# A graph network's edge stage: buffers filled by ScalarE and added to by indirect reads, and type look-ups four chunks at once

**Profile.** How to read it: one execution, slowest core, us unless ns; L and a number is a source line. 1 busy time by engine, 2 the same in 40 slices (tenths; PEclk the granted TensorE clock), 3 DMA queues, 4 the chain that set the end, 5 groups by cost and what they waited for, 6 DMA issues and landing times.

```text
span 2709.2 us, 63833 instructions
## 1 busy us (share of the span) xinstructions
PE 1420.0 (52%) x27550; PEld 1321.8 (49%) x27550; DVE 1799.9 (66%) x2216; ACT 555.8 (21%) x1027; POOL 966.0 (36%) x926
## 2 busy tenths in 40 slices
PE   2118999320023242324232423248977759999499
PEld 2118999320013231323231323247867758999388
DVE  8769998650256575657565656583269999997532
ACT  0003333110022232222222222231000003333100
POOL 0470000027777777777777777200000000000000
PEclk9978999655555555555555555559975558999799
DMA  2018100032355665566565655746757740000376
GB/s 56 11 29 343 58 0 0 0 98 88 111 166 177 223 202 175 181 219 206 170 201 199 212 164 189 220 179 260 280 197 275 276 156 2 1 0 0 148 267 242
DMA packets 118799, 405.11 MB, mean 150 GB/s; under 512 B 35606, under 2 KB 40286, under 8 KB 108584
## 3 DMA queue, kind: packets, MB, share of 16 engines
q1 hardware_dynamic: 54760, 203.57, 20.4%
q10 hardware_dynamic: 31824, 118.44, 12.2%
q0 software_dynamic: 32112, 81.68, 10.7%
HBM read 281.28 MB, written 122.32 MB: 149 GB/s over the span
## 4 chain that ended last, share of the span: by engine, by line
POOL 31%; PE 26%; DVE 21%; issue 14%; DMA 6%; DVEq 2%; ACT 1%; POOLq 0%; SPq 0%; ACTq 0%
POOL LO L490 16%; POOL STR L490 7%; PE bank L843 6%; PE bank L854 6%; POOL AGG L490 6%; PE bank L902 5%; PE bank L997 5%; DVE HW L1251 4%; DVE rT L1641 2%; DMA STR<-p_tab,idxA 2%; DVE LO L1172 2%; DMA p_flat<-STR 1%; DVE c L1078 1%; DVE HM L1627 1%; POOL srcE L477 1%
## 5 line engine op out<-in xcount | busy, mean ns | idle before, releaser
L490 POOL DMA_INDIRECT LO<-p_tab,idxA x416 | 424.6, 1021 | 501.5 <-DMA p_tab<-STR 375.1
L1503 DVE TENSOR_TENSOR STR<-STR,bank 128x4096 f32<-128x4096 f32 x25 | 110.5, 4421 | 347.2 <-DMA STR<-p_flat,rowI 347.1
L854 PE MATMUL bank<-TB,STR 128*128 128x128 f32 x2600 | 340.1, 282 | 0.9 <-issue 0.9
L854 PEld LDWEIGHTS bank<-TB,STR 128*128 128x128 f32 x2600 | 307.5, 193 | 1.1 <-issue 1.1
L927 PE MATMUL bank<-HW,LO 128*128 128x50 f16 x3328 | 153.5, 216 | 279.8 <-DVE HW L1537 274.7
L927 PEld LDWEIGHTS bank<-HW,LO 128*128 128x128 f16 x3328 | 141.1, 118 | 287.4 <-issue 200.6
L602 ACT COPY STR<-bank 128x400 f32<-128x400 f32 x416 | 184.4, 495 | 341.4 <-PE bank L843 341.4
L1246 DVE TENSOR_TENSOR LO<-loP,iotaR 128x2048 f16<-128x2048 f16 x208 | 252.1, 1212 | 0.0
L954 PE MATMUL bank<-ident,wS 128*128 128x128 f32 x13 | 6.1, 471 | 462.8 <-DVEq L1521 462.8
L843 PE MATMUL bank<-HW,LO 128*128 128x50 f16 x6656 | 216.0, 187 | 56.5 <-DVE HW L1251 29.0
L490 POOL DMA_INDIRECT STR<-p_tab,idxA x208 | 218.4, 1050 | 63.4 <-issue 63.4
(11 more groups left out here) (219 smaller groups left out, 2538.5 us busy)
## 6 DMA issues: line engine op xcount, KB each, us to landing
X<-tl_dram ACTq DMA_DIRECT2D x104, 512.0 KB
STR<-lo_dram SPq DMA_DIRECT2D x104, 512.0 KB, 4.4
strips<-rT ACTq DMA_DIRECT2D x104, 400.0 KB
STR<-strips SPq DMA_DIRECT2D x13, 3200.0 KB, 10.4
STR<-strips SPq DMA_DIRECT2D x26, 1600.0 KB, 6.7
p_flat<-LO SPq DMA_DIRECT2D x1, 26112.0 KB, 70.4
p_flat<-LO SPq DMA_DIRECT2D x26, 512.0 KB, 3.9
strips<-STR ACTq DMA_DIRECT2D x7, 1600.0 KB, 7.1
```

The source lines that it names most:

```text
L490: pool.indirect_dma_start(out=PG[u][:, t, :], out_offset=None, in_=p_tab, in_offset=bass.IndirectOffsetOnAxis(ap=idxA[:, c, t:t + 1], axis ...
L854: return pe.matmul(bank[4 + par][:, q * F:(q + 1) * F], STR[:, par, q, h, :], TB[:, h, :], start=(h == 0), stop=(h == B - 1))
L1503: v.tensor_tensor(slots(q), slots(q), bank[6][:, None, q * HID:(q + 1) * HID].broadcast_to([P, SLOT, HID]), ALU.add).then_inc(blk_added, 1)
```

**Old kernel.**

| what | value |
|---|---|
| median of 3 runs | 2712.88 us |
| the profiled execution, its own time | 2711.05 us |
| its span in the trace | 2709.2 us |
| GpSimd's first and last gather of P rows in it | 586.18 us, 1714.40 us |
| last chunk of the edge stage on VectorE ends | 1836.25 us |
| VectorE busy over the span | 1799.9 us (66%) |
| GpSimd busy | 966.0 us (36%) |
| TensorE busy | 1420.0 us (52%) |
| ScalarE busy | 555.8 us (21%) |

**Reference program.**

```python
# layer 1: one weight for each edge
edge_feat = concatenate([x[row], x[col]], axis=-1)
h = gelu(edge_feat @ mlp_w1 + mlp_b1)           # 64 hidden values for each edge
edge_weight = sigmoid(h @ mlp_w2 + mlp_b2)[:, 0]
# layer 2: a number for each edge's type (200 types)
attn = sigmoid((x[src_idx] + rel_emb[edge_type]) @ W_attn.T)
```

**Modification.** ScalarE now copies a block's Q rows into `GB`, broadcast over the 64 slots, and the indirect reads of `p_flat` add to what lies there. A block is read in two halves of 32 slots (8 KB a partition each) instead of one read of 16 KB. VectorE's addition is gone. A type is now split at 5 bits: a look-up compares the low 5 bits of four chunks at once, each chunk on 32 partitions, and multiplies by a block-diagonal table of 4 x 7 columns. A pair has 2 such look-ups instead of 8, and `take` selects among 7 columns. The table needs the type column stored to memory and read back by 5 small DMAs in place.

```diff
                 def slots(b):
-                    if b >= 2:
-                        pool.wait_ge(blk_used, b - 1)
+                    pool.wait_ge(blk_filled, b + 1)
...
-                    pool.indirect_dma_start(out=GB[b % 2], out_offset=None, in_=p_flat,
-                                            in_offset=bass.IndirectOffsetOnAxis(ap=rowI[:, b:b + 1], axis=0)).then_inc(blk_got[b % 2], 16)
+                    for h, first_row in enumerate((rowI, rowJ)):
+                        pool.indirect_dma_start(out=GB[b % 2][:, h * SLOT * HID // 2:(h + 1) * SLOT * HID // 2], out_offset=None,
+                                                in_=p_flat, in_offset=bass.IndirectOffsetOnAxis(ap=first_row[:, b:b + 1], axis=0),
+                                                compute_op=ALU.add).then_inc(blk_got[b % 2], 16)
...
+                def fill(b):
+                    if b >= 2:
+                        act.wait_ge(blk_used, b - 1)
+                    act.copy(GB[b % 2].rearrange("p (s f) -> p s f", f=HID),
+                             QB[:, b, None, :].broadcast_to([P, SLOT, HID])).then_inc(blk_filled, 1)
+
                 def gelu(b):
-                    act.wait_ge(blk_added, b + 1)
+                    act.wait_ge(blk_got[b % 2], 32 * (b // 2 + 1))
...
                     gelu(min(2 * k + 1, B - 1))
+                    if 2 * k + 2 < B:
+                        fill(2 * k + 2)
                     sigmoid(k)
+                    if 2 * k + 3 < B:
+                        fill(2 * k + 3)
...
-                def add(b):
-                    q = b % 2
-                    link(v.tensor_copy(bank[6][:, q * HID:(q + 1) * HID], QB[:, b, :]))
-                    v.wait_ge(blk_got[q], 16 * (b // 2 + 1))
-                    v.tensor_tensor(slots(q), slots(q), bank[6][:, None, q * HID:(q + 1) * HID].broadcast_to([P, SLOT, HID]),
-                                    ALU.add).then_inc(blk_added, 1)
...
-                    v.tensor_scalar(BR[t % 2], BR[t % 2], iotaP[:, 0:1], None, ALU.is_equal).then_inc(br_hot, 1)
+                    v.tensor_scalar(BR[t % 2], BR[t % 2], lowP[:, 0:1], None, ALU.is_equal).then_inc(br_hot, 1)
...
                     for c in range(4):
                         if k > 0:
                             pair_chunk((k - 1) * CPB + 4 + c)
-                        if not last:
-                            types((k + 1) * CPB + c)
+                        if c == 1 and not last:
+                            types(2 * k + 2)
                     if not last:
+                        take(2 * k + 2)
                         logits(2 * k)
-                        add(2 * k + 1)
                         logits(2 * k + 1)
```

More of the change, by code:

```diff
@@ L40 @@
 HS = 4096.0
+TL, TG, TH = 32, 4, 7
 WS = 32768.0
@@ L105, in build @@
         BR = [xf[:, i * CW * P // 2:(i + 1) * CW * P // 2].bitcast(BF16) for i in range(2)]
-        VR = xf[:, CW * P:CW * P + 2 * P].rearrange("p (h d) -> p h d", h=2)
-        HR = xf[:, CW * P + 2 * P:CW * P + 3 * P].bitcast(BF16).rearrange("p (h d) -> p h d", h=2)
+        TN = CW * TG * TH
+        VR = xf[:, CW * P:CW * P + TN].rearrange("p (j c h) -> p j c h", j=CW, c=TG)
+        HR = xf[:, CW * P + TN:CW * P + TN + TN // 2].bitcast(BF16).rearrange("p (j c h) -> p j c h", j=CW, c=TG)
         AC = [rT[:, i * CW * B2:(i + 1) * CW * B2].rearrange("p (x d) -> p x d", d=CW) for i in range(2)]
@@ L160, in build @@
         rowf = sb("rowf", [P, B])
+        scn2 = sb("scn2", [P, B])
         rowI = sb("rowI", [P, B], I32)
+        rowJ = sb("rowJ", [P, B], I32)
         c1 = sb("c1", [P, BE])
@@ L171, in build @@
         stab = sb("stab", [P, 3, B], BF16)
-        rtab = sb("rtab", [P, 3, 2], BF16)
+        rtab = sb("rtab", [P, 3, TG * TH], BF16)
+        rblk = sb("rblk", [P, TG, TH])
+        rlow = sb("rlow", [P, TH])
+        rmask = sb("rmask", [P, TG])
+        lowP = sb("lowP", [P, 1])
         rcol = sb("rcol", [P, 2])
@@ L276, in build @@
         blk_got = [sem(f"blk_got{i}") for i in range(2)]
-        blk_added = sem("blk_added")
+        blk_filled = sem("blk_filled")
         blk_gelu = sem("blk_gelu")
@@ L283, in build @@
         br_taken = sem("br_taken")
+        rcol_made = sem("rcol_made")
+        rcol_put = sem("rcol_put")
+        rlow_got = sem("rlow_got")
         s_ready = sem("s_ready")
@@ L355, in rows @@
                 sp.dma_start(tl_dram.rearrange("k d e -> d k e"), bfT.rearrange("p (k q) s -> p k (q s)", q=2)).then_inc(lo_stored, 16)
+                sp.wait_ge(rcol_made, 1)
+                with nc.allow_non_contiguous_dma(reason="the types' column"):
+                    sp.dma_start(r_tab.rearrange("(b p) o -> p (b o)", p=P), rcol[:]).then_inc(rcol_put, 16)
+                    sp.wait_ge(rcol_put, 16)
+                    for c in range(TG):
+                        sp.dma_start(rlow[c * TL:(c + 1) * TL, :],
+                                     r_tab[0:TL * TH, :].rearrange("(h l) o -> l (h o)", l=TL)).then_inc(rlow_got, 16)
                 sp.wait_ge(p_ready, 1)
@@ L499, in slots @@
                         pool.wait_ge(p_put[u], 16 * ((ready - u + 3) // 4))
-                    pool.indirect_dma_start(out=GB[b % 2], out_offset=None, in_=p_flat,
-                                            in_offset=bass.IndirectOffsetOnAxis(ap=rowI[:, b:b + 1], axis=0)).then_inc(blk_got[b % 2], 16)
+                    for h, first_row in enumerate((rowI, rowJ)):
+                        pool.indirect_dma_start(out=GB[b % 2][:, h * SLOT * HID // 2:(h + 1) * SLOT * HID // 2], out_offset=None,
+                                                in_=p_flat, in_offset=bass.IndirectOffsetOnAxis(ap=first_row[:, b:b + 1], axis=0),
+                                                compute_op=ALU.add).then_inc(blk_got[b % 2], 16)
                 for c in range(4):
                     gather(c)
-                pool.wait_ge(q_saved, 1)
                 for b in range(B):
@@ L606, in edge_stage @@
             def edge_stage():
-                tld = tl_dram.rearrange("k (c d) e -> (k c) (d e)", d=CW)
+                tld = tl_dram.rearrange("k (c h d) e -> k h c (d e)", c=TG, h=2)
                 def broadcast(t):
-                    act.dma_start(BR[t % 2], tld[t:t + 1, :].broadcast_to([P, CW * P])).then_inc(br_got[t % 2], 16)
+                    act.dma_start(BR[t % 2], tld[t // 2, t % 2][:, None, :].broadcast_to([TG, TL, CW * P])).then_inc(br_got[t % 2], 16)
                 def next_types(t):
-                    if t + 2 < NCH:
+                    if t + 2 < 2 * PB:
                         act.wait_ge(br_looked, t + 1)
@@ L649, in sigmoid @@
                                    bias=b2_s[:, 0:1]).then_inc(sig_done, 1)
+                act.wait_ge(q_saved, 1)
+                act.wait_ge(p_stored, 16)
+                fill(0)
+                fill(1)
                 act.wait_ge(lo_stored, 32)
@@ L654, in edge_stage @@
                 broadcast(1)
-                for t in range(CPB):
+                for t in range(2):
                     next_types(t)
@@ L662, in edge_stage @@
                             save_pair((k - 1) * CPB + 4 + c)
-                        next_types((k + 1) * CPB + c)
+                        if c == 1:
+                            next_types(2 * k + 2)
                     gelu(min(2 * k + 1, B - 1))
+                    if 2 * k + 2 < B:
+                        fill(2 * k + 2)
                     sigmoid(k)
+                    if 2 * k + 3 < B:
+                        fill(2 * k + 3)
                     for c in range(4):
                         save_pair(k * CPB + c)
-                        next_types((k + 1) * CPB + 4 + c)
+                        if c == 1:
+                            next_types(2 * k + 3)
                 for c in range(4, CPB):
@@ L935, in pair_chunk, with types @@
                     m.then_inc(n_built, 1)
[L937 to L941, removed]
+                def types(k, h, first):
+                    pe.wait_ge(br_hot, k * 2 + (h + 1))
+                    if not first:
+                        pe.wait_ge(br_taken, k * 2 + (h - 1))
                     for d in range(CW):
-                        o = 2 * (c * CW + d)
                         for w in range(3):
-                            m = pe.matmul(bank[4][:, o:o + 2], BR[c % 2][:, d * P:(d + 1) * P], rtab[:, w, :],
+                            m = pe.matmul(bank[4 + h][:, d * TG * TH:(d + 1) * TG * TH], BR[h][:, d * P:(d + 1) * P], rtab[:, w, :],
                                           start=(w == 0), stop=(w == 2))
@@ L958, in even_half @@
                         pair_chunk(k - 1, 4 + c, False)
-                        if more:
-                            types(k + 1, c, False)
+                        if c == 1 and more:
+                            types(k + 1, 0, False)
                 def odd_half(k, first):
@@ L965, in odd_half @@
                         pair_chunk(k, c, first and c == 0)
[L966 to L971, removed]
```

(56 more changed lines are left out.)

**After the run.** New time over old: 1.0296, so slower.

The changed kernel takes 2794.73 us (median of 4 runs, 2788.37 to 2795.35); beside it the kernel before took 2713.36 us. The ratio is 1.0296, with an interval of 1.0281 to 1.0312: 3% slower. The span of the profiled execution grew from 2709.2 to 2792.8 us, by 83.6 us.

A forecast was written before the change was run, and what follows sets the result against it. GpSimd's indirect DMAs were taken to pace the edge stage, with VectorE's work counting in the tail. The terms +32 - 12 - 32 + 2 + 6 gave about -4 to -6 us: 2706 us, range 2680 to 2742 us.

The forecast's parts named there:

- the likeliest case: Whole kernel: faster than before, chance 0.47, against 0.18 for within 0.2% and 0.35 for slower.
- GpSimd's row of indirect DMAs paces the edge stage: Stage from 586 to about 1717 us: indirect DMAs without data waits, 1.05 us each and 0.30 us of issue between two.
- VectorE's additions lie off the path: Edge stage: 25 additions of 4.42 us and most removed look-up work do not count; VectorE idles 347 us ahead of additions.
- the fills are ready in time: Edge stage: fills need nothing of VectorE later than the block before last and should be ready when GpSimd comes.
- with 78 fewer look-up operations of 0.75 us I estimate 10 to 13 us back: GpSimd in the edge stage: fewer slowed instructions while VectorE builds one-hots; entered in the sum as -12 us.
- The 1.26 us that I gave for building one-hots: GpSimd's instructions: claimed to take 1.26 to 1.32 us instead of 0.94 while VectorE builds one-hots.
- at about 1.3 us: GpSimd in the edge stage: 25 more instructions for the new half reads at this price each, +32 us.
- The tail: Last blocks: additions, broadcast wait, look-ups and short waits go, GELU runs beside VectorE, -32 us; slower accumulating reads +6 us.
- 20 us was assumed: Block read in the tail: two accumulating halves take 20 us against 13.45 us for a plain read, putting 6 us in.
- The table's preparation: Preparing the look-up table adds 1 or 2 us; entered in the sum as +2 us.
- The way to the slower side that I named: Edge stage: accumulating reads of 40 us or more a block delay gathers, GpSimd waits, and the kernel ends near 2740 us.

**Why the prediction was wrong.**

The forecast was 2706 us (2680 to 2742), the likeliest case slightly faster; 2794.73 us was measured. What it said of the bottleneck held: GpSimd's row of indirect DMAs paces the edge stage, VectorE's additions lie off the path, and the fills are ready in time. Two terms on GpSimd and one in the tail were off.

**Main cause: each of the two parts lengthens GpSimd's row of instructions, which sets the pace.** GpSimd came to the last block but one 102.2 us later. Of this, 55.5 us are the block reads (46 instructions of 1.565 us and 0.305 us of issue up to there, instead of 23 of 1.022 and 0.305 us) and 45.0 us are slower gathers (895.9 instead of 850.9 us busy). The tail gave back 18.9 us. With the fills and accumulating reads alone the kernel took 49.5 us more than before, with the look-ups alone 33.4 us more.

- **The step that failed in sign: "with 78 fewer look-up operations of 0.75 us I estimate 10 to 13 us back".** I took VectorE's interference as proportional to its work. Measured is +45.0 us instead of -12. What the removed compares themselves had cost did come back: 62 gathers began in one before, for 17 us beyond their undisturbed 0.94 us, and 2 after. (The 1.26 us that I gave for building one-hots is the time of a gather begun in such a compare.) What I had at nothing are the holds, single gathers of 2.88 or 5.94 us, which grew from 19 to 76 us. With the new look-ups alone the gathers took 56 us more than before and 20 of them were held for 5.94 us. A one-hot chunk is three VectorE operations with both inputs in SBUF (0.57, 1.22 and 0.98 us), and the removed compares, of one tensor input, were what cut the runs of chunks short: in the kernel before a gather that began 0.54 us into a chunk was held 2.88 us, to 0.8 us behind that chunk; afterwards two chunks and the selection's compare follow each other and it is held 5.94 us. With short compares of one tensor input put back between the chunks, results unused, no gather was over 5 us and the changed kernel took 2746.0 us; one of its gathers had the same start, 0.54 us into a chunk, and took 2.88 us. How often it happens hangs on where GpSimd's instructions begin against VectorE's chunks: a memset of 0.46 us ahead of a pair's chunks cut the gathers of over 5 us from 11 to 3 and the kernel by 46.8 us. The Trainium skill says, in "SBUF — State Buffer", section "Who interferes with whom", that a VectorE instruction with two SBUF inputs contends with a GpSimd instruction that reads SBUF. The trace of the kernel before agrees: all 79 gathers that began in a chunk's second operation, a compare with both inputs in SBUF, took 1.31 us or more, and all 158 that began in an operation with one input in SBUF and one in PSUM took 0.94 to 0.96 us. The same section infers that `tensor_tensor` does not stall the generation of DMA descriptors. Here the measurement differs, with 5.94 us instead of 0.94 us for an indirect DMA during a run of `tensor_tensor` operations.
- **The step that was too small: a half read "at about 1.3 us".** The 25 extra instructions were priced about right (with the accumulation left out, each of the 50 half reads takes 0.94 us, and 0.30 us of issue), but accumulation adds 0.62 us to every one of them: 31 us over the kernel. I had priced only how many instructions there are and left their length as it was. +32 was forecast, +55.5 us measured up to the last block but one.
- **The tail:** -32 + 6 us forecast, -18.9 us measured. The additions and the wait of 14.5 us went as said. An accumulating read of a block took 15.2 us in the loop and 22 us in the tail, from its first half's issue to the GELU; 20 us was assumed.
- **The table's preparation:** 1 to 2 us forecast; the gathers began 1.5 us later. With the fills and accumulating reads alone, which need no such table, they already began 1.0 us later, so how much of it is the table's is not shown.
- **The way to the slower side that I named** (an accumulating read of 40 us or more, GpSimd waiting for data) did not occur: GpSimd's only data wait was 26.0 us ahead of the last block, where before it was 30.8 us. The kernel ended slower than even that case, by another way.

With the measured terms the sum is +55.5 + 45.0 + 1.5 - 18.9 = +83 us, against 83.6 us between the spans.

What stays open: a gather that begins 0.54 us into a chunk, 0.05 us after the start of its second operation, is held to the end of the run of two-input operations, and one that begins at 1.20 us only to the end of that second operation (1.32 us). The traces show the two cases and not the arbitration behind them, and the start alone does not settle it: one of the gathers that began at 0.54 us in the changed kernel took 1.99 us.

**What to carry to other kernels.**

When GpSimd issues the DMAs that pace a stage, count its instructions and what each costs in that form; an accumulating indirect DMA was 1.56 us against 0.94 us for a plain one. Work taken from an engine off the path is not free of risk if it had separated operations that hold up the one on the path: look for single instructions of several times the usual length, not only at group means. And before a change is judged by such a stage, shift one engine by half a microsecond; here a memset of 0.46 us a pair, with nothing else changed, was worth 47 us.

**What the runs showed of the hardware.**

- An accumulating indirect DMA of 128 rows of 8 KB kept GpSimd 1.56 us, the same one without accumulation 0.94 us, and a plain one of 16 KB rows 0.94 us undisturbed: the bytes did not matter, the accumulation did.
- A run of VectorE `tensor_tensor` operations with both inputs in SBUF can hold one indirect DMA instruction of GpSimd for up to 5.94 us, over two chunks of three operations and one more. The hold ended 0.8 us after the last of them, when a compare with one tensor input followed (2.88 us in the kernel before), an operation with one input in PSUM (5.94 us after), or a pause (11 of 2.88 us after). Whether it comes depends on the start: 0.54 us into a chunk 21 of 22 gathers were held for 2.88 or 5.94 us after the change; at 1.20 us one took 1.32 us.
- A bf16 compare with one tensor input (0.75 us) lengthened gathers too: one that began 0.30 us into it took 1.26 us and ended 0.8 us after the compare did. One that began in an operation with one input in SBUF and one in PSUM took 0.94 to 0.96 us (158 in the kernel before).
- The contention sets the phase itself: a gather begun in a chunk's last operation ahead of a look-up's compare took 1.73 us, which put the next one 0.54 us into the next chunk. This happened 22 times after the change, with a hold each time, and the hold of 5.94 us came back in 11 pairs, about 98.8 us apart (1183.65, 1282.31, 1381.09 us). That the landing of GpSimd's own reads, which starts VectorE's work, keeps the two engines at that distance is likely and not shown.
